# A transformer block with two expert layers: the opening of attention reordered, and the wait for the next scores moved onto a fill

## The diff under test

The layer norm of attention is taken in two parts instead of four: the two tiles of the first batch, then the other fourteen. The first batch is projected from `xnT` directly, each projection into a bank of its own; its first key tile is rotated by VectorE, the second by GpSimd as before. The transposes of the last three groups of four tiles, their copies, and the normalisation of the last two groups move into the first steps. `scale_y` no longer waits for the next scores: a fill of one element (`scores_ready`) does that behind it. The loop over far tiles is put into a condition.

```diff
-        LN_TILES = ([range(TILES)], [range(4 * g, 4 * g + 4) for g in range(4)], [range(12), range(12, TILES)])
-        PROLOGUE = ("kv0", "kv1", "q0", "kT0", "kT1", "q1")
+        LN_TILES = ([range(TILES)], [range(TPB), range(TPB, TILES)], [range(12), range(12, TILES)])
+        PROLOGUE = ("kv0", "kv1", "kT0", "kT1")
+        FIRST_BANK = {"q0": 3, "kv0": 0, "kv1": 1, "q1": 2, "kT0": 6, "kT1": 0}
...
# GpSimd
-            pool.wait_ge(s_done, 1)
-            rotate_keys(0, 0, 0, use(-1, "kv0") + 1, 0)
             rotate_keys(0, 1, 0, use(-1, "kv1") + 1, 0)
...
# TensorE
+            def first_kv_proj(j):
+                mm(bank[FIRST_BANK[f"kv{j}"]][:, :], xnT[:, j * P:(j + 1) * P], wkv[:, :], start=True, stop=True)\
+                    .then_inc(s_proj, 1)
+            def first_q_proj(g):
+                if g == 1:
+                    pe.wait_ge(s_done, 1)
+                for k in range(2):
+                    last = mm(bank[FIRST_BANK[f"q{g}"]][:, k * T:(k + 1) * T],
+                              wq[:, 4 * g + 2 * k:4 * g + 2 * k + 2, :].rearrange("p h d -> p (h d)"), xnT[:, 0:T],
+                              start=True, stop=True)
+                last.then_inc(s_first_q, 1)
...
# in a step of attention
+                    if first and p < 3:
+                        if p == 2:
+                            pe.wait_ge(s_xnT, 7)
+                        ln_transposes(1, p + 1)
+                    if first and p == 1:
+                        pe.wait_ge(s_first_raw, 2)
...
+                    if first and p == 3:
+                        pe.wait_ge(s_xnT, 8)
...
# ahead of the steps
+                pe.wait_ge(s_first_xn, 1)
+                for t in range(TPB):
+                    last = nc.tensor.transpose(bank[4][:, t * P:(t + 1) * P], xn[:, t, :], ident)
+                last.then_inc(s_first_xt, 1)
+                pe.wait_ge(s_first_xnT, 1)
+                first_q_proj(0)
+                first_kv_proj(0)
+                first_kv_proj(1)
+                first_q_proj(1)
                 ln_transposes(1, 0)
-                kv_proj(0, 0, use(-1, "kv0"))
-                kv_proj(0, 1, use(-1, "kv1"))
-                q_proj(0, 0, use(-1, "q0"))
-                ln_transposes(1, 1)
-                ln_transposes(1, 2)
-                ln_transposes(1, 3)
-                k_transposes(0, 0, use(-1, "kT0"))
-                k_transposes(0, 1, use(-1, "kT1"))
-                q_proj(0, 1, use(-1, "q1"))
-                pe.wait_ge(s_xnT, 8)
+                k_transposes(0, 0, 0, FIRST_BANK["kT0"])
+                k_transposes(0, 1, 0, FIRST_BANK["kT1"])
...
# ScalarE, in a step, and ahead of the steps
+                        if first and p < 3:
+                            copy_xnT(1, p + 1)
...
                 root(1, 0)
+                act.wait_ge(s_first_xt, 1)
+                nc.scalar.copy(xnT[:, 0:T], bank[4][:, 0:T]).then_inc(s_first_xnT, 1)
+                copy_first_q(0)
+                root(1, 1)
+                copy_first_q(1)
                 copy_xnT(1, 0)
                 act.wait_ge(s_xnT, 5)
-                copy_x(0, 0)
-                root(1, 1)
-                root(1, 2)
-                copy_q(0, 0, use(-1, "q0"))
-                copy_xnT(1, 1)
-                root(1, 3)
-                copy_xnT(1, 2)
-                copy_xnT(1, 3)
-                act.wait_ge(s_xnT, 8)
-                copy_q(0, 1, use(-1, "q1"))
...
# VectorE: end of the first expert layer, and the opening
-                near_tiles(n)
+                if n == 0:
+                    for i in range(FAST, TILES):
+                        vec.bn_stats(stats[:, i, :], x[:, i, :])
+                    step(add_near(n, 0))
...
-                statistics(1, 0)
-                normalise_tokens(1, 0)
+                for i in range(TPB):
+                    last = vec.bn_stats(stats[:, i, :], x[:, i, :])
+                step(last)
+                aggregate(LN_TILES[1][0])
+                add_near(0, 1).then_inc(s_done, 1)
+                token_scales(1, 0)
+                for i in range(TPB):
+                    last = vec.tensor_scalar(xn[:, i, :], x[:, i, :], meanvar[:, i, 0:1], rstd[:, i:i + 1],
+                                             ALU.subtract, ALU.mult)
+                last.then_inc(s_first_xn, 1)
+                dve.wait_ge(s_done, 1)
+                for i in range(TPB, FAST):
+                    last = vec.bn_stats(stats[:, i, :], x[:, i, :])
+                step(last)
+                aggregate(LN_TILES[1][1])
...
+                def rotate_first_keys():
...
+                    for a in range(2):
+                        vec.tensor_tensor(half1[:, :, a, :], k[:, :, a, :],
+                                          cos_k[:, 0, :].unsqueeze(1).to_broadcast(r3), ALU.mult)
+                        last = vec.tensor_tensor(half2[:, :, a, :], k[:, :, 1 - a, :],
+                                                 (nsin_k, sin_k)[a][:, 0, :].unsqueeze(1).to_broadcast(r3), ALU.mult)
+                    step(last)
+                    vec.memset(scores_here[:, :], 0.0).then_inc(s_kpart, 1)
+                    vec.tensor_tensor(kd[:, 0, :], kvn[1][:, 0, 0:G * D], kvn[1][:, 0, G * D:2 * G * D], ALU.add)\
+                        .then_inc(s_kr, 1)
...
-                def scale_y(b, p, next_scores=None):
+                def scores_ready(next_scores):
+
+                    wait(dve, s_qk, next_scores + 1)
+                    wait(dve, s_exp, next_scores * 2 - 1)
+                    vec.memset(scores_here[:, :], 0.0)
+
+                def scale_y(b, p):
 
                     wait(dve, s_pv, b * PAIR + (p + 1))
                     wait(dve, s_rb, b * PAIR + (p + 1))
-                    if next_scores is not None:
-                        wait(dve, s_qk, next_scores + 1)
-                        wait(dve, s_exp, next_scores * 2 - 1)
                     vec.tensor_tensor(yT[:, p % PAIR, :], bank[6][:, 0:T], inv_rows[:, p % 2, :], ALU.mult)\
                         .then_inc(s_y, 1)
...
# VectorE, in a step
                     if p >= 2 or not first:
-                        scale_y(b, p - 2, None if last and p == PAIR - 1 else P_next)
+                        scale_y(b, p - 2)
+                    if first and p < 2:
+                        normalise_group(1, range(4 * p + 8, 4 * p + 12))
+                    if not (last and p == PAIR - 1):
+                        scores_ready(P_next)
-                copy_kv(0, 0, 0, use(-1, "kv0"))
-                copy_kv(0, 1, 0, use(-1, "kv1"))
-                statistics(1, 1)
-                for part in (2, 3):
-                    statistics(1, part)
-                    normalise_tokens(1, part - 1)
-                normalise_tokens(1, 3)
-                cosines(0, 0, use(-1, "q0") + 1)
-                copy_kT(0, 0, 0, use(-1, "kT0"))
-                copy_kT(0, 1, 0, use(-1, "kT1"))
+                copy_kv(0, 0, 0, use(-1, "kv0"), FIRST_BANK["kv0"])
+                rotate_first_keys()
+                copy_kv(0, 1, 0, use(-1, "kv1"), FIRST_BANK["kv1"])
+                token_scales(1, 1)
+                normalise_group(1, range(TPB, 4))
+                cosines(0, 0, None)
+                normalise_group(1, range(4, 8))
+                copy_kT(0, 0, 0, use(-1, "kT0"), FIRST_BANK["kT0"])
+                copy_kT(0, 1, 0, use(-1, "kT1"), FIRST_BANK["kT1"])
                 add_sines(0, 0)
```

More of the change, by code:

```diff
@@ L161, in macaron_block @@
         kcut = [0]
+        scores_here = sb("scores_here", [1, 1])
         def attn_c(n):
@@ L244, in macaron_block @@
         s_done = sem("ffn_done")
+        s_first_xn = sem("first_batch_xn")
+        s_first_xt = sem("first_batch_xnT_psum")
+        s_first_xnT = sem("first_batch_xnT")
+        s_first_q = sem("first_queries_psum")
+        s_first_raw = sem("first_queries_copied")
         s_xb = sem("xb")
@@ L276, in macaron_block @@
         NEAR_BANK = (1, 5)
-        LN_TILES = ([range(TILES)], [range(4 * g, 4 * g + 4) for g in range(4)], [range(12), range(12, TILES)])
-        PARTS_BEFORE = (0, 1, 5)
-        LN_BANK = (0, 4, 0)
-        PROLOGUE = ("kv0", "kv1", "q0", "kT0", "kT1", "q1")
+        LN_TILES = ([range(TILES)], [range(TPB), range(TPB, TILES)], [range(12), range(12, TILES)])
+        PARTS_BEFORE = (0, 1, 3)
+        LN_BANK = ((0, 1, 2, 3), (5, 6, 7, 7), (0, 1, 2, 3))
+        PROLOGUE = ("kv0", "kv1", "kT0", "kT1")
+        FIRST_BANK = {"q0": 3, "kv0": 0, "kv1": 1, "q1": 2, "kT0": 6, "kT1": 0}
         BODY = ("q2", "kv0", "kv1", "q3", "kT0", "q0", "kT1", "q1")
@@ L320, in swap_halves @@
             def swap_halves(b, g, copied):
-                wait(sp, s_pcopy, copied)
+                if copied is None:
+                    sp.wait_ge(s_first_raw, g + 1)
+                else:
+                    wait(sp, s_pcopy, copied)
                 for h in range(4):
@@ L333, in _ @@
             store_table(0)
-            swap_halves(0, 0, use(-1, "q0") + 1)
```

(119 more changed lines are left out.)

## The program it belongs to

```python
# x: (8, 256, 128) float32; 16 query heads, 4 key/value heads, head size 64
x = x + 0.5 * moe_ffn(layernorm(x))     # 64 experts of width 64, top 8 of 4 groups, and a shared expert
x = x + attention(layernorm(x))
x = x + 0.5 * moe_ffn(layernorm(x))

def attention(x):
    q, k, v = x @ Wq, x @ Wk, x @ Wv
    q, k = rope(q), rope(k)
    att = softmax(where(tril, q @ k.T / sqrt(64), -inf))
    return (att @ v) @ Wo
```

## The kernel as it stood

| | before |
|---|---|
| device time, median of 3 | 519.52 us (519.32 to 522.71) |
| profiled execution: its time, its span | 519.51 us, 517.4 us |
| busy share of the span: PE, DVE, ACT, POOL | 82%, 65%, 61%, 37% |
| chain that ended last, by engine | PE 62%, DVE 15%, ACT 7%, issue 7% |
| mean granted TensorE clock | 0.906 |

### One profiled run, no edit

How to read it: one execution, slowest core, us unless ns; L and a number is a source line. 1 busy time by engine, 2 the same in 40 slices (tenths; PEclk the granted TensorE clock), 3 DMA queues, 4 the chain that set the end, 5 groups by cost and what they waited for, 6 DMA issues and landing times.

```text
span 517.4 us, 11801 instructions
## 1 busy us (share of the span) xinstructions
PE 424.9 (82%) x3536; PEld 298.2 (58%) x3536; DVE 334.1 (65%) x1452; ACT 316.6 (61%) x1015; POOL 190.5 (37%) x250
## 2 busy tenths in 40 slices
PE   0946789956899999997999997999999774668994
PEld 0824567623467676665676664766666452456772
DVE  4788578837465565655665746566667479757883
ACT  1456354422478788786687776887888744654441
POOL 2003775004163543632533525436323100277700
PEclk9985699975599999999999999999999997558999
DMA  8951322000110101011111010110111011222202
GB/s 272 407 164 45 82 80 63 3 1 21 31 32 22 43 22 42 22 43 25 35 26 41 21 43 22 25 37 23 39 38 27 2 50 31 57 75 76 75 9 84
DMA packets 24079, 29.17 MB, mean 56 GB/s; under 512 B 7888, under 2 KB 18256, under 8 KB 23760
## 3 DMA queue, kind: packets, MB, share of 16 engines
q1 hardware_dynamic: 20800, 21.41, 14.4%
q0 software_dynamic: 3072, 6.30, 4.5%
q10 hardware_dynamic: 144, 0.76, 0.4%
HBM read 15.87 MB, written 4.19 MB: 39 GB/s over the span
## 4 chain that ended last, share of the span: by engine, by line
PE 62%; DVE 15%; ACT 7%; issue 7%; DMA 3%; POOL 3%; DVEq 1%; SPq 0%; ACTq 0%; POOLq 0%
PE bank L704 9%; PE bank L682 8%; PE bank L673 6%; PE bank L655 5%; PE bank L670 5%; PE bank L590 5%; PE bank L716 5%; PE bank L640 4%; PE bank L691 4%; POOL bufB L360 3%; DVE bufB L1262 3%; PE bank L574 2%; DMA bufB<-gather_table,token_u 2%; PE bank L548 2%; PE bank L535 2%
## 5 line engine op out<-in xcount | busy, mean ns | idle before, releaser
L360 POOL DMA_INDIRECT bufB<-gather_table,token_u x64 | 64.0, 1000 | 94.1 <-DVE token_u L1075 75.5
L893 ACT COPY bufB<-bank 128x384 f32<-128x384 f32 x128 | 61.2, 478 | 48.7 <-PE bank L682 41.1
L1262 DVE TENSOR_TENSOR bufB<-bank,bufB 128x256 f32<-128x256 f32 x64 | 27.2, 425 | 91.3 <-PE bank L673 84.0
L394 POOL TENSOR_TENSOR inv_wide<-rinv,const 128x256 f32<-128x256 f32 x64 | 52.0, 812 | 89.6 <-DVE rinv L1253 89.6
L682 PE MATMUL bank<-const,bufC 128*128 128x128 f32 x384 | 69.1, 289 | 0.3 <-ACT bufC L886 0.3
L886 ACT ACTIVATE bufC<-bufB,nmax 128x256 f32<-128x256 f32 x128 | 63.8, 498 | 0.0
L682 PEld LDWEIGHTS bank<-const,bufC 128*128 128x128 f32 x384 | 42.0, 142 | 35.9 <-issue 28.5
L884 ACT ACTIVATE bufC<-bufB,nmax 128x128 f32<-128x128 f32 x128 | 52.1, 407 | 15.3 <-DVE nmax L1272 14.5
L385 POOL TENSOR_TENSOR bufA<-bufA,const 128x512 f32<-128x512 f32 x32 | 36.1, 1127 | 58.7 <-DMA bufA<-bufA 58.7
L1272 DVE CUSTOM_DVE_ANT_0 bufB<-bank,const 128x256 f32<-128x256 f32 x128 | 53.7, 419 | 0.0
L1269 DVE CUSTOM_DVE_ANT_0 bufB<-bank,const 128x128 f32<-128x128 f32 x128 | 35.3, 276 | 10.6 <-issue 5.5
(11 more groups left out here) (146 smaller groups left out, 893.7 us busy)
## 6 DMA issues: line engine op xcount, KB each, us to landing
bufA<-bufA SPq DMA_DIRECT2D x128, 64.0 KB, 2.0
w_gu<-gate_up_dram SPq DMA_DIRECT2D x1, 4096.0 KB, 12.7
w_down<-down_dram SPq DMA_DIRECT2D x1, 2048.0 KB, 17.0
gather_table<-xn SPq DMA_DIRECT2D x2, 1024.0 KB, 10.6
x<-x_dram SPq DMA_DIRECT2D x4, 256.0 KB, 6.3
gather_table<-wdense SPq DMA_DIRECT2D x2, 512.0 KB, 4.1
bufB<-gather_table,token_u POOLq DMA_INDIRECT x64
const<-shape_constants_dram ACTq DMA_DIRECT2D x1, 747.0 KB, 5.0
```

The source lines that it names most:

```text
L360: nc.gpsimd.indirect_dma_start(out=rows[:, j, :], out_offset=None, in_=table, in_offset=bass.IndirectOffsetOnAxis(ap=token_u[:, j:j + 1], ...
L893: nc.scalar.copy(pT[:, h % 4, :], bank[4 + h % 2][:, 0:3 * P]).then_inc(s_pt, 1)
```

## Timing with the edit

The kernel now needs 3.6% less time.

The changed kernel takes 501.38 us (median of 4 runs, 499.42 to 504.40) beside 519.72 us before: a ratio of 0.964, 95% interval 0.958 to 0.9701, so 18 us less. Its profiled execution took 501.31 us with a span of 499.4 us; the mean granted clock is 0.908.

The account below looks back on a forecast made before the run. Bounds: the opening's dependent chain to the first scores, and in the steps TensorE's idle time before the inverse rows. Net 8.5 us from the opening plus 8 us from the scaling make 16.5 us, 519.5 to 503 us; 80% range 496 to 511.

Parts of the forecast that it names:

- First scores at about 121.5 us: In the opening, normalising two tiles first and running keys beside queries starts the first scores 11.5 us earlier.
- 2.09 us for two projections of keys and values: In the opening, the time counted for two projections on the keys' path, which runs beside the queries; keys near 121 us.
- 3 us given back in the first steps by the rest of the layer norm: In the first attention steps, the remaining transposes and normalisations, beside the half clock, cost 3 us of the opening's gain.
- the forecast's net: The opening's gain of 11.5 us less 3 us given back in the first steps: 8.5 us.
- 8 us from the scaling of y: In the attention steps, scaling freed of the wait removes 8 of TensorE's 10.3 us idle in front of the inverse rows.
- The idle time only moves: VectorE delays first steps at half clock, idle moves to transposes behind exponentials: about 526 us; slower by over 1%: 0.04.

## Looking back

### Why the prediction was right in the total and wrong in its terms

The prediction was 503 us, 496 to 511; measured were 501.38 us. The main cause is the one it gave, in two parts that the runs separate. The kernel before with nothing but the wait moved off the scaling of y took 506.86 us instead of 519.20, and the changed kernel with that wait put back, so the new opening alone, took 510.42 us. That the total is as close as it is, is partly luck: errors of the terms cancel.

- *First scores at about 121.5 us.* They came at 123.70. The step that failed is the assumption that VectorE's own order holds nothing up ahead of them: four normalisations took 3.33 us beside GpSimd's two sine operations (2.14 us) and 1.11 us alone, and the copies of the keys stood behind them. With that one line moved behind the copies the first scores came at 121.45 us, of which 1.1 to 1.6 us are the line's; the rest was there before it acts and isn't settled. The Trainium skill (GPSIMD Engine Reference, Specifications) says that GpSimd shares its SBUF interfaces with VectorE, and that operations of VectorE with two SBUF inputs or in a two-port mode contend with it; the trace agrees, with 3.33 against 1.11 us. The forecast also took 2.09 us for two projections of keys and values; that is one of them in the row it went by. The two took 2.09 and 2.06 us before, and 2.68 us together after.
- *3 us given back in the first steps by the rest of the layer norm.* This was nearly right. From the first scores to the addition of the first batch's attention to x the opening alone took 50.79 us at a granted clock of 0.94; the kernel before, with no more than 12 or 32 idle fills at the start of VectorE's program, took 48.65 and 48.53 us at 0.93 and 0.94: about 2.2 us given back. (The profiled execution of the kernel before had 50.43 us, but at 0.89.) Beside the kernel with the wait alone moved the changed one is 7.5 us ahead at that addition, 172.15 against 179.65 us, where the forecast's net was 8.5.
- *8 us from the scaling of y.* The mechanism was right and the size too small. The wait moved alone saved 12.3 us; every batch without a jump back went from 34.17 to 32.08 us. The forecast went by the idle time that the profile notes in front of the inverse rows, 1.06 us in such a batch, and that is less than what the wait cost. Counted from the start of the last transpose ahead of them to their own start, the four places of a batch took 2.15 us and now take 0.44 us, so 1.71 of the 2.09 us lie there. Another 0.23 us lie in front of the key and value projection, which waits for ScalarE's copy of the queries out of the same bank; why that wait became shorter wasn't tested by itself.
- *The idle time only moves.* The forecast named this as the way to a slower kernel, and put it at the transposes behind the exponentials and at the half clock of the first steps. Little of that came: the page notes 0.5 us of idle time in front of those transposes, and 0.3 before. What came is a cost at the loop: each jump back of VectorE cost 2.73 and 2.42 us before and 5.82 and 4.88 us after, TensorE stood 3.49 us instead of 1.40, and its granted clock, 1.00 in that stretch before, was 0.66 over the ten microseconds from the stop on. What makes it is the place of the loop in VectorE's code, which the added instructions moved from 532 to 544 instructions ahead of it. 32 idle fills at the start of the changed kernel's VectorE program made it 492.42 us; 12 of them in the kernel before, which put its loop at 544 too, made it slower by 6.3 us, 525.32 against 519.01. The forecast has no term for this. Without the growth of the jump's cost the change would be worth some 5.5 us more, an estimate from the two jumps.
- *What the place does.* The second pause of VectorE comes at instruction 547 or 548 in all five kernels that show one, wherever the loop starts, and the changed kernel has a small third one 256 instructions further on; in the kernel before, the first of these places lies where VectorE waits for ScalarE anyway. The six loops that pause for 2.6 to 3.4 us behind the jump reach over both places; the two that pause for 0.48 us at most start behind the first one. The page lists 40 or 41 transfers of instructions on one queue for the kernels that pause, and 31 for the two others. The Trainium skill (Runtime: NRT & Kernel Launch, Instruction fetch mechanics) says that an engine gets its instructions in blocks of 256 ahead of their use, by a DMA queue of its own, and that a taken branch to a target outside the two blocks at hand stops it until a DMA has brought the block. The runs agree: with block ends at these two places the loops that pause lie in three blocks, and the two others in two. That the pauses are such fetches is inferred from this; the profile doesn't tie a transfer to VectorE.

What is left open: 1.7 us of the 18.0 lie behind attention, in the second expert layer, 97.4 to 95.7 us. The four kernels measured without the new opening took 97.4 to 97.8 us there, the four with it 94.9 to 96.0. In those without it the third group of gathered rows reaches TensorE 6.3 to 6.5 us behind the second, and in the four with it 5.0 to 5.5 us. The lines that come with the opening include the condition around the far tiles' loop; which of them moves the gather wasn't tried.

### What to carry to other kernels

A wait that is hung on an operation only to hold back what follows also holds that operation; an operation of one element can carry it, and here that was worth more than the reordered opening. When code is added in front of a long loop (281 to 301 instructions of VectorE here), look at the first instructions behind the jump back for idle time put down to "issue", and before a change of a per cent is judged, shift both kernels by a few dozen instructions: the place alone moved these by 9.0 and 9.7 us. Don't place work of VectorE that GpSimd can slow in front of short copies that the critical path waits for.

### What the runs showed of the hardware that had not been expected

- Thirty-two idle instructions ahead of all work made a kernel of 501.4 us faster by 9.0 us, and twelve made one of 519.0 us slower by 6.3 us.
- A stop of TensorE of 1.40 us left its granted clock at 1.00 in this loop, and stops of 3.33 and 3.49 us were followed by stretches of ten microseconds with 0.83 and 0.66, that is a part of them at the lower of its two levels, 1.2 instead of 2.4 GHz. The scores' four matmuls took 0.80 us then instead of 0.49. With the wait alone moved, stops of 1.88 and 1.65 us were followed by such stretches with 0.83 too.
- The idle time that the profile notes in front of a matmul can be less than what its wait cost: 0.25 us were noted where 0.41 us were lost.
- The clock alone can move a stretch of one kernel: from the first scores to the first addition of a batch's attention to x the kernel before took 50.43 us at a granted clock of 0.89, and with 12 idle fills far ahead of it 48.65 us at 0.93, with the same two waits of TensorE (0.75 and 0.77 us) in both.
- Well placed, the jump back isn't free of cost but nearly: 0.36 to 1.36 us, for loops of 285 and 297 instructions.
